# A graph network on one core: gathers from the raw input at the start, part of the second layer prepared inside the loop, index loads ahead, and one gathered tile in 96 fetched row by row by SyncE

## The chip, the cores and the metric

One core of one Trainium2 chip runs the whole kernel. The metric is device time in microseconds, the median of several runs. Engines are named as in the profile: PE (TensorE matmul) with PEld (its weight load), DVE (VectorE), ACT (ScalarE), POOL (GpSimd) and SP (SyncE). SP and POOL issue the DMAs.

## The reference

There are 3125 nodes with 32 features and 103,125 edges sorted by destination. Both layers are "x + message passing of relu(layernorm(x))".

```
h = max(layernorm(x), 0)
w = silu(silu(edge_radial @ W1 + b1) @ W2 + b2) @ W3 + b3      # 256 weights per edge, four 8x8 matrices
m0 = ALPHA * ((hs[src]*sh0) @ W00 + dot(hv[src], sh1) @ W110 / sqrt(3))
m1 = ALPHA * (hs[src] outer sh1 by W01 + (hv[src]*sh0) by W10)
x = x + (self part of h) + segment_sum([m0, m1], dst) / 4
h = max(layernorm(x), 0)
x = x + segment_sum(h[src], dst) / max(in-degree, 1)
```

## The kernel before

**Tiling.** Edges are cut into tiles of 128 and groups of TG = 8 tiles: GROUPS = 101 groups, 806 tiles with edges. Nodes lie in BLOCKS = 25 blocks of 128. One group is a step of a software pipeline: every engine runs its own loop `every_group` (four steps a turn, groups 1 to 96; groups 0 and 97 to 100 are written out), and the engines meet through semaphores alone.

**Preamble.** SP loads x, weights, the first groups and the index tables (L297 to L312). DVE normalizes x in 25 blocks (L705 to L724), and SP stores h to the DRAM table `h_table` (L312). DVE then builds tables and tests the edge list (L750 to L786), and the verdict `dense` (L788) chooses between the fast branch (L968, taken here) and a general one. PE and ACT meanwhile compute the self part into `agg_t`.

**Gathers.** POOL waits until h is stored. Then it issues one indirect DMA per tile (L364), which fetches the 128 source rows of a tile from `h_table` into `h_src`, a ring of four groups. For group g+4 it waits for that group's indices and until DVE (L816, semaphore `hv_sh1_ready`) and ACT (L628, `scaled_ready`) have read group g. SP loads for group g+4 the radial features (L290), indices (L292) and edge attributes (L293), all three behind waits on `layer1_ready`, `scaled_ready` and `terms_ready` of group g.

**A step g.** PE computes edge weights (L440, L447), adds up the messages of group g-1 (`aggregate`, L470), runs the two small layers of group g+1 (L399, L403), turns the sums of g-1 (L478), and counts (source, destination) pairs with one-hot matmuls (L460) for the second layer: `counts` is a matrix of node by node counts. ACT runs the silus (L577, L582), copies counts (L637, L640), builds one-hots (L611, L618), and prepares group g+1 from the gathered rows (L625, L628). DVE, in its order of issue: loads six registers (L251) and copies places of g+1 (L796); one-hots (L804); products of half 0 (L841, L846); sums (L859, L866); products of half 1, where L841 waits for PE's L470; reductions (L881, L882); one-hots of g+1; adds the turned sums (L890); and last the first work on the gathered rows of g+1 (L816, L825). A turn of DVE's loop lies behind L825 of every fourth step.

**End.** After layer0_done PE turns `agg_t` into blocks (L534), 9 and then 16. ACT copies them (L680, L681), and DVE normalizes and splits each part (L705 to L718, L1015 to L1017). PE multiplies the counts with the parts: 225 matmuls for the first 9 blocks, 400 for the other 16 (L549). DVE divides and adds in four banks (L1031 to L1037), and SP stores each bank (L345, L347).

```
HALVES = ((0, 9), (9, BLOCKS))
def gather(slot, use, tiles):                     # POOL
    pool.wait_ge(idx_landed[slot], 16 * use)
    for t in range(tiles):
        nc.gpsimd.indirect_dma_start(h_src[:, slot, t, :], None, h_table, ...)
if wait:                                          # SP, load of group g+4
    sp.wait_ge(layer1_ready, g - 3)
    sp.wait_ge(scaled_ready, g - 3)
    sp.wait_ge(terms_ready, 2 * g - 6)
```

## Time and profile before

| | |
|---|---|
| median of 3 runs | 1101.85 us (1101.73 to 1102.12) |
| the profiled execution | 1102.56 us |
| its span in the trace | 1100.7 us |
| PE busy | 937.4 us (85%) |
| DVE busy | 926.4 us (84%) |
| ACT busy | 737.6 us (67%) |
| POOL busy | 782.1 us (71%) |

The trace's times count from the start of the span. "Busy" leaves out register, branch and semaphore instructions. "Idle before, releaser" says what ended an engine's idle time; "issue" means that the profile shows nothing that it waited for, so that the engine's own sequencer was at work.

### The profile page before, as it was taken

The numbers are of one execution on the slowest core, as the hardware profiler recorded it, in microseconds if no ns is written. First come the engines' busy times: TensorE is split into PE (matmuls) and PEld (weight loads), VectorE is DVE, ScalarE is ACT, GpSimd is POOL, SyncE is SP. The second block draws the span as 40 slices with busy tenths as digits, with TensorE's granted clock in tenths as the row PEclk, the third lists the DMA queues.
The fourth block names the chain that finished last, engine by engine and source line by source line (L and its number), as shares of the span: only waits on it lengthen the run. The fifth ranks groups of instructions, "written<-read, shape, count | busy, mean of one in ns | idle before, by whom it ended". The sixth has DMA issues, their size and how long they took to land.

```text
span 1100.7 us, 26623 instructions
## 1 busy us (share of the span) xinstructions
PE 937.4 (85%) x5791; PEld 409.5 (37%) x5791; DVE 926.4 (84%) x2336; ACT 737.6 (67%) x3059; POOL 782.1 (71%) x813
## 2 busy tenths in 40 slices
PE   5888888888888888888888888888888888888857
PEld 2333333333333333333333333333333333333337
DVE  7788888888888888889888888888888888888865
ACT  4577677667667766766776676677677667767740
POOL 2777777777777777777777777777777777777700
PEclk9999999999999999999999999999999999999989
DMA  4011111111111111111111111111111111111101
GB/s 96 15 20 20 17 19 19 18 18 19 18 17 19 19 18 18 19 19 17 19 18 18 18 18 19 17 18 19 17 18 19 19 17 19 19 17 19 16 3 19
DMA packets 69132, 21.74 MB, mean 20 GB/s; under 512 B 53806, under 2 KB 67104, under 8 KB 69104
## 3 DMA queue, kind: packets, MB, share of 16 engines
q0 software_dynamic: 25792, 13.26, 8.2%
q1 hardware_dynamic: 43312, 8.15, 4.1%
q8 instruction: 13, 0.21, 0.1%
q14 instruction: 15, 0.12, 0.0%
HBM read 20.52 MB, written 0.81 MB: 19 GB/s over the span
## 4 chain that ended last, share of the span: by engine, by line
POOL 67%; issue 25%; PE 3%; DVE 2%; POOLq 1%; DMA 1%; ACT 1%; DVEq 0%; SPq 0%; ACTq 0%
POOL h_src L364 67%; PE ps L549 2%; DMA h_table<-counts 0%; DMA counts<-x 0%; POOLq L362 0%; PE ps L470 0%; DMA h_src<-h_table,idx_sb 0%; POOLq L370 0%; POOLq L361 0%; POOLq L274 0%; POOLq L65 0%; PE ps L447 0%; ACT lhs L628 0%; ACT hot L611 0%; DVE stat L705 0%
## 5 line engine op out<-in xcount | busy, mean ns | idle before, releaser
L364 POOL DMA_INDIRECT h_src<-h_table,idx_sb x806 | 781.3, 969 | 262.8 <-issue 245.3
L470 PE MATMUL ps<-work,hot 128*40 128x344 f32 x1616 | 274.8, 459 | 1.3 <-ACT hot L618 0.4
L841 DVE TENSOR_TENSOR work<-ps,lhs 128x768 f32<-128x768 f32 x202 | 192.4, 952 | 27.9 <-PE ps L470 27.1
L447 PE MATMUL ps<-w_sb,y 64*128 64x256 f32 x1616 | 209.4, 379 | 0.0
L611 ACT ACTIVATE hot<-iota_w,cur 128x40 f32<-128x40 f32 x808 | 200.1, 329 | 0.0
L460 PE MATMUL ps<-hot 128*128 128x300 f16 x808 | 156.0, 295 | 47.1 <-ACT shared L640 46.2
L846 DVE TENSOR_TENSOR work<-ps,lhs 128x768 f32<-128x768 f32 x202 | 191.0, 945 | 0.0
L628 ACT ACTIVATE lhs<-h_src,sh_sb 128x32 f32<-128x32 f32 x808 | 181.9, 307 | 0.0
L582 ACT ACTIVATE y<-ps,b_sb 128x256 f32<-128x256 f32 x202 | 84.8, 471 | 119.8 <-PE ps L403 119.8
L637 ACT CAST counts<-ps 128x275 f32 x404 | 161.2, 399 | 5.5 <-PE ps L460 4.1
L447 PEld LDWEIGHTS ps<-w_sb,y 64*128 64x128 f32 x1616 | 155.1, 190 | 15.6
L804 DVE TENSOR_TENSOR hot<-iota_k,key_table 128x1200 f16<-128x1200 f16 x202 | 156.4, 774 | 0.0
L470 PEld LDWEIGHTS ps<-work,hot 128*40 128x40 f32 x1616 | 89.1, 116 | 133.8 <-issue 112.5
L625 ACT COPY lhs<-h_src 128x64 f32<-128x64 f32 x101 | 24.7, 244 | 169.9 <-DMA h_src<-h_table,idx_sb 169.9
L399 PE MATMUL ps<-packed 16*128 16x512 f32 x202 | 114.1, 644 | 6.8 <-DMA packed<-rad 6.8
L460 PEld LDWEIGHTS ps<-hot 128*128 128x128 f16 x808 | 54.3, 97 | 173.5 <-ACT shared L640 149.8
L403 PE MATMUL ps<-y,w_sb 128*128 128x512 f32 x202 | 114.6, 649 | 3.5 <-ACT y L577 3.5
L875 DVE TENSOR_TENSOR counts<-counts,shared 128x25 f16 x404 | 103.9, 257 | 0.8 <-ACT shared L640 0.4
L796 DVE CAST cur<-place_table 128x8 f32 (+1 forms) x101 | 21.1, 209 | 94.7 <-issue 94.7
L478 PE MATMUL ps<-ident_w,agg_sb 128*32 128x40 f32 x202 | 23.4, 197 | 89.3 <-DVE agg_sb L882 89.3
L804 DVE TENSOR_TENSOR hot<-iota_a,lane_table 128x512 f16<-128x512 f16 x202 | 86.0, 426 | 0.6 <-issue 0.5
L859 DVE TENSOR_REDUCE t<-work 128x32 f32<-128x256 f32 x202 | 82.8, 410 | 0.0
(108 smaller groups left out, 734.7 us busy)
## 6 DMA issues: line engine op xcount, KB each, us to landing
h_src<-h_table,idx_sb POOLq DMA_INDIRECT x806
packed<-rad SPq DMA_DIRECT2D x101, 32.0 KB
idx_sb<-src SPq DMA_DIRECT2D x101, 4.0 KB
sh_sb<-sh SPq DMA_DIRECT2D x101, 16.0 KB
counts<-src SPq DMA_DIRECT2D x1, 404.0 KB, 3.4
counts<-dst SPq DMA_DIRECT2D x1, 404.0 KB, 4.0
counts<-first SPq DMA_DIRECT2D x1, 404.0 KB, 5.2
h_table<-counts SPq DMA_DIRECT2D x1, 400.0 KB, 5.2
```

The lines of the kernel that those rows point to most:

```text
L364: nc.gpsimd.indirect_dma_start(h_src[:, slot, t, :], None, h_table, bass.IndirectOffsetOnAxis(ap=idx_sb[:, slot, t:t + 1], axis=0)).then_i ...
L399: nc.tensor.matmul(mlp_ps, w1_sb, rad_sb[:, slot, :], start=True, stop=True).then_inc(layer1_ready, 1)
L403: nc.tensor.matmul(mlp_ps, w2_sb[:, :], y2[:, slot % 2, :], start=True, stop=True).then_inc(layer2_ready, 1)
L447: m = nc.tensor.matmul(tpw_ps[:, half, t * NTP:(t + 1) * NTP], y2[q, slot % 2, edges:edges + P], w3_sb[q, :], start=False, stop=(k == 1))
L460: m = nc.tensor.matmul(cnt_ps[:, pair % 2, :], oh_a[:, half, t % TH, :], oh_k[:, half, t % TH, :], start=(t % 2 == 0), stop=(t % 2 == 1))
L470: m = nc.tensor.matmul(agg_ps[t % 2 * UPPER:t % 2 * UPPER + WG, :], oh_w[:, t, :], terms[:, t, 0:MV], start=(t < 2), stop=(t >= TG - 2))
L611: m = nc.scalar.activation(oh_w[:, t, :], iota_w[:, :], ACT.Abs, scale=-1.0, bias=cur[:, slot % 4, t:t + 1])
L628: m = nc.scalar.activation(lhs[:, slot % 2, t, 0, :], h_src[:, slot, t, :], ACT.Copy, scale=sh_sb[:, slot, t, 0:1])
L637: nc.scalar.copy(counts[:, :, bass.ds(base + 1, WT - 1)], window[:, :, 1:WT]).then_inc(counts_written, 1)
L804: nc.vector.tensor_tensor(to[:, half, :, :].rearrange("p t (m d) -> p t m d", d=2), iota[:, :].rearrange("p (m d) -> p m d", d=2).unsqueez ...
L841: nc.vector.tensor_tensor(terms[:, ts, VEC:ROW].rearrange("p t (k w u) -> p t k w u", k=3, w=MUL), w[:, :, 0:192].rearrange("p t (k w u) - ...
L846: nc.vector.tensor_tensor(vec_terms[:, ts, :, 0:64], w[:, :, 192:256].unsqueeze(2).to_broadcast((P, TH, 3, 64)), lhs_v[:, slot % 2, ts, :] ...
```

## The change

- **Early gathers.** POOL gathers groups 0 and 1 (RAW = 2) from the input x, not from h, as soon as their indices have landed. These index loads are the first DMAs of SP. DVE normalizes the 16 gathered tiles itself (12 chained steps of `layer_norm`, the last in four pieces) after the verdict, ahead of the main branch. From group 2 on POOL waits for h_table as before.
- **Finished blocks.** After step SPLIT = 72 the loop of PE, ACT and DVE is broken once. Destinations being sorted, the first EB = 16 blocks are complete then (a new test checks it). PE turns them, DVE normalizes and splits them (`finish(0)`), ACT takes their root, each inside the loop. At the end only 9 blocks are normalized, PE starts on the 400 matmuls of the 16 blocks as soon as it has turned the 9, turns the 16 once more for the final sum, and does the last 225. ACT's copies of x move behind the second normalization, and the final addition is two instructions a bank.
- **Indices ahead.** SP's wait for `terms_ready` no longer stands ahead of the index load.
- **Row by row.** In each of CYCLES = 8 cycles of 12 groups, tile 7 of the last group's slot 3 isn't gathered by POOL. SP loads its 128 node numbers into registers, 12 at a time, and issues one 128-byte DMA a row into `row_tile`, then one DMA from there into `h_src`, waits for it, and counts `row_tiles_ready`. POOL issues 8 gathers fewer; ACT and DVE wait for one more semaphore in every fourth step.
- **Loops and branches.** Every engine's loop is now nested (8 cycles of 3 turns of four steps), POOL's is one of 12 groups, SP's as well. The general branch comes first in the code and the fast one is the Else. The ring for POOL's descriptors is half as large.

```diff
-HALVES = ((0, 9), (9, BLOCKS))
+EB = 16
+ROOTS = 3
+HALVES = ((0, EB), (EB, BLOCKS))
+SPLIT_ROUNDS = 18
+SPLIT = 4 * SPLIT_ROUNDS
 LOW = 2048.0
 EARLY = 19
 EPS = 1e-5
+CYCLE = 12
+CYCLES = (GROUPS - 5) // CYCLE
+ROWS_AT_ONCE = 12
+RAW = 2
+RAW_VARIANCE, RAW_STEPS = 6, 12

 C_MSG = (2.0 * MUL) ** -0.5 / 16.0 ** 0.5
 C_VEC = C_MSG / 3.0 ** 0.5
 C_SELF = MUL ** -0.5


...
-
-        def every_group(eng, step):
-
+        CENTRED_STEP = 3
+
+        row_tiles = [0, 1]
+
+        def every_group(eng, step, split=None, step_after=None):
+
+            inner = CYCLE // 4
+
+            def cycles(of, start, end):
+
+                with eng.Fori(start, end) as i:
+                    row_tiles[0] = i
+                    with eng.Fori(0, inner) as j:
+                        row_tiles[1] = j + 1
+                        for k in range(1, 5):
+                            of(CYCLE * i + 4 * j + k, k % 4, inner * i + j + 1 + k // 4, False, False)
             step(0, 0, 1, True, False)
-            rounds = (GROUPS - 2) // 4
-            with eng.Fori(0, rounds) as i:
-                for k in range(1, 5):
-                    step(4 * i + k, k % 4, i + 1 + k // 4, False, False)
-            for g in range(4 * rounds + 1, GROUPS):
+            if split:
+                cycles(step, 0, SPLIT // CYCLE)
+                split()
+                cycles(step_after or step, SPLIT // CYCLE, CYCLES)
+            else:
+                cycles(step, 0, CYCLES)
+            row_tiles[:] = CYCLES, 1
+            for g in range(CYCLE * CYCLES + 1, GROUPS):
                 step(g, g % 4, g // 4 + 1, False, g == GROUPS - 1)

         def bases_of(engine, pair, n):
@@ -252,8 +291,10 @@
...
-        def landed(g, use):
-
+        def landed(g, slot, use):
+
+            if slot == 3:
+                return 16 * (TG * CYCLE // 4 - 1) * row_tiles[0] + 16 * TG * row_tiles[1]
             filled = isinstance(g, int) and g == GROUPS - 1
             return 16 * TG * use - (16 * EMPTY if filled else 0)

...
+            def load_indices(g, slot):
+                sp.dma_start(idx_sb[:, slot, :], src[:, bass.ds(g * TG, TG)]).then_inc(idx_landed[slot], 16)
+
             def load(g, slot, wait):

                 if wait:
+                    sp.wait_ge(scaled_ready, g - 3)
+                    load_indices(g, slot)
                     sp.wait_ge(layer1_ready, g - 3)
-                    sp.wait_ge(scaled_ready, g - 3)
-                    sp.wait_ge(terms_ready, 2 * g - 6)
                 sp.dma_start(rad_sb[:, slot, :], rad[bass.ds(g, 1), :, :].rearrange("a p n -> (a p) n")
                              ).then_inc(rad_landed[slot], 16)
-                sp.dma_start(idx_sb[:, slot, :], src[:, bass.ds(g * TG, TG)]).then_inc(idx_landed[slot], 16)
+                if wait:
+                    sp.wait_ge(terms_ready, 2 * g - 6)
+                elif g >= RAW:
+                    load_indices(g, slot)
                 sp.dma_start(sh_sb[:, slot, :, :], sh[bass.ds(g, 1), :, :].rearrange("a p (t c) -> (a p) t c", c=4)
                              ).then_inc(sh_landed[slot], 16)
...
-                load(g + 4, slot, True)
-            loads(0, 0, 1, True, False)
-            rounds = (GROUPS - 6) // 4
-            with sp.Fori(0, rounds) as i:
-                for k in range(1, 5):
-                    loads(4 * i + k, k % 4, i + 1, False, False)
-            for g in range(4 * rounds + 1, GROUPS - 4):
-                loads(g, g % 4, 1, False, True)
+            sp.sem_inc(row_tiles_ready, 1)
+            sp.wait_ge(row_list_landed, 16)
+            sp.wait_ge(h_stored, 16)
+
+            def fetch_rows(cycle, start, end):
+
+                nodes_of = nc.values_load_multi_w_load_instructions(
+                    row_sb[0:1, bass.ds(cycle * P + start, end - start)], engines=[mybir.EngineType.SP], min_val=0,
+                    max_val=N - 1, skip_runtime_bounds_check_because="sources are node numbers")[1]
+                for k, node in enumerate(nodes_of):
+                    sp.dma_start(row_tile[start + k:start + k + 1, :], h_table[bass.ds(node, 1), :]).then_inc(rows_fetched, 16)
+
+            load(4, 0, True)
+            with sp.Fori(0, CYCLES) as i:
+                for k in range(1, CYCLE):
+                    load(CYCLE * i + k + 4, k % 4, True)
+                    fetch_rows(i, (k - 1) * ROWS_AT_ONCE, min(k * ROWS_AT_ONCE, P))
+                target = CYCLE * i + CYCLE + 3
+                load(target + 1, 0, True)
+                sp.wait_ge(hv_sh1_ready, target - 3)
+                sp.wait_ge(rows_fetched, 16 * P * i + 16 * P)
+                sp.dma_start(h_src[:, 3, TG - 1, :], row_tile[:, :]).then_inc(row_tile_copied, 16)
+                sp.wait_ge(row_tile_copied, 16 * i + 16)
+                sp.sem_inc(row_tiles_ready, 1)
             with sp.If(general(sp)):
                 sp.wait_ge(messages_stored, 16 * GROUPS)
                 sp.wait_ge(ones_ready, 1)
...
-            pool.wait_ge(h_stored, 16)
-
-            def gather(slot, use, tiles):
+
+            def gather(slot, use, tiles, first_step):
                 pool.wait_ge(idx_landed[slot], 16 * use)
+                if first_step and slot == RAW:
+                    pool.wait_ge(h_stored, 16)
                 pool.sem_inc(gathers_start, 1)
                 for t in range(tiles):
+                    to, table = h_src[:, slot, t, :], h_table
+                    if first_step and slot < RAW:
+                        to, table = raw[0][:, slot * TG + t, :], x
                     nc.gpsimd.indirect_dma_start(
-                        h_src[:, slot, t, :], None, h_table,
+                        to, None, table,
                         bass.IndirectOffsetOnAxis(ap=idx_sb[:, slot, t:t + 1], axis=0)).then_inc(sources_landed[slot], 16)

             def fetch_sources(g, slot, use, first_step, last):
                 if not first_step:
                     pool.wait_ge(hv_sh1_ready, g - 3)
                     pool.wait_ge(scaled_ready, g - 3)
-                gather(slot, use, TG - EMPTY if last else TG)
-
-            fetch_groups(pool, fetch_sources)
+                gather(slot, use, TG - EMPTY if last else TG, first_step)
+
+            for g in range(4):
+                fetch_sources(g, g, 1, True, False)
+            with pool.Fori(0, CYCLES) as i:
+                for k in range(4, CYCLE + 4):
+                    pool.wait_ge(hv_sh1_ready, CYCLE * i + k - 3)
+                    pool.wait_ge(scaled_ready, CYCLE * i + k - 3)
+                    gather(k % 4, 3 * i + k // 4 + 1, TG - 1 if k == CYCLE + 3 else TG, False)
+            for g in range(CYCLES * CYCLE + 4, GROUPS):
+                fetch_sources(g, g % 4, g // 4 + 1, False, g == GROUPS - 1)
             with pool.If(general(pool)):
                 nc.gpsimd.iota(iota_all, pattern=[[1, ACOLS]], base=0, channel_multiplier=0,
                                allow_small_or_imprecise_dtypes=True).then_inc(iota_all_ready, 1)
@@ -392,8 +468,10 @@

         @block.tensor
         def _(pe):
-            def layer1(g, slot, use, first_of_all=False):
+            def layer1(g, slot, use, first_of_all=False, early_done=False):
...
+            def turn_blocks(to, b0, b1):
+
+                for b in range(b0, b1):
+                    m = nc.tensor.transpose(to[:, b - b0, :], agg_t[:, b * P:(b + 1) * P], ident_w[0:F, 0:F])
+                m.then_inc(x1_ready, 1)
+
+            def turn_early():
+                pe.wait_ge(aggregate_added, SPLIT + 1)
+                pe.wait_ge(silu2_ready, 2 * SPLIT + 4)
+                turn_blocks(turned_ps[0], *HALVES[0])
+
+            def step_after(g, slot, use, first_step, last):
+                step(g, slot, use, first_step, last, early_done=True)
+
+            def step(g, slot, use, first_step, last, early_done=False):

                 weights(g, slot, 0, first_step)
                 if not first_step:
                     aggregate(g - 1, 0)
                 if not last:
...
+            def second_layer(part):
+
+                k0, k1 = HALVES[part]
+                pe.wait_ge(parts_ready, part + 1)
+                for b in (*range(BLOCKS - 2), BLOCKS - 1, BLOCKS - 2):
+                    cols = min(P, N - b * P)
+                    closes = part == 1 and (b % BB == BB - 1 or b == BLOCKS - 2)
+                    for k in range(k0, k1):
+                        m = nc.tensor.matmul(result_ps(b)[0:cols], counts[:, k, b * P:b * P + cols],
+                                             parts[part][:, k - k0, :], start=(b % BB == 0 and k == 0),
+                                             stop=(closes and k == BLOCKS - 1))
+                    if closes:
+                        m.then_inc(sums_ready, 1)
+
+            with pe.If(general(pe)):
                 every_group(pe, only_weights)
...
+            with pe.Else():
+                every_group(pe, step, turn_early, step_after)
+                aggregate(GROUPS - 1, 0)
+                aggregate(GROUPS - 1, 1)
+                turn(GROUPS - 1)
+                pe.wait_ge(layer0_done, 1)
+                turn_blocks(turned_ps[1], *HALVES[1])
+                second_layer(0)
+                turn_blocks(again_ps, *HALVES[0])
+                second_layer(1)

         @block.scalar
         def _(act):
@@ -601,6 +690,9 @@
...
+            def root_of(k):
+                b0, b1 = HALVES[k]
+                nc.scalar.activation(checks[:, 10 + k:11 + k], checks[:, 9:10], ACT.Sqrt)
+                act.wait_ge(second_step, k * HALF_STEPS + VARIANCE_STEP - 1)
+                nc.scalar.activation(stat[:, 1, b0:b1], stat[:, 3, b0:b1], ACT.Sqrt).then_inc(root_ready, 1)
+
+            def early_root():
+                root_of(0)
+
+            with act.If(general(act)):
                 every_group(act, only_silu)
                 act.wait_ge(messages_stored, 16 * GROUPS)
-            nc.scalar.activation(checks[:, 9:10], checks[:, 8:9], ACT.Sqrt)
-            for k, (b0, b1) in enumerate(HALVES):
-                act.wait_ge(x1_ready, k + 1)
-                turned = nodes(ps[:, k, 0:(b1 - b0) * F])
-                nc.scalar.copy(x_1[:, b0:b1, 0:MUL], turned[:, :, 0:MUL])
-                nc.scalar.copy(x_1[:, b0:b1, MUL:F].rearrange("p b (w i) -> p b i w", i=3),
-                               turned[:, :, MUL:F].rearrange("p b (i w) -> p b i w", i=3)).then_inc(x1_copied, 1)
-            for k, (b0, b1) in enumerate(HALVES):
-                act.wait_ge(second_step, k * HALF_STEPS + VARIANCE_STEP - 1)
-                nc.scalar.activation(stat[:, 1, b0:b1], stat[:, 3, b0:b1], ACT.Sqrt).then_inc(root_ready, 1)
+                root_of(0)
+            with act.Else():
+                every_group(act, step, early_root)
+            root_of(1)
+            act.wait_ge(h1_ready, 2)
...
+            n_raw = [0]
+
+            def follow(ins):
+                n_raw[0] += 1
+                ins.then_inc(raw_step, 1)
+                dve.wait_ge(raw_step, n_raw[0])
+            for g in range(RAW):
+                dve.wait_ge(sources_landed[g], landed(g, g, 1))
+            layer_norm(raw[0], h_src[:, 0:RAW, :, :].rearrange("p s t f -> p (s t) f"), raw[1], raw[2], raw_stat, follow, 2,
...
+            def finish(half):
+
+                b0, b1 = HALVES[half]
+                n = b1 - b0
+                n_second[0] = half * HALF_STEPS
+                of, h, sq, put = turned_ps[half], h_parts[half][:, :, :], sq_parts[half], parts[half]
+                dve.wait_ge(x1_ready, half + 1)
+                layer_norm(of, h, h, sq, stat[:, :, b0:b1], then, half + ROOTS, 0, n)
+                dve.sem_inc(h1_ready, 1)
+                then(nc.vector.tensor_copy(put[:, :, 0:F], h))
...
+            def finish_early():
+                dve.wait_ge(counts_ready, 4 * SPLIT + 4)
+                finish(0)
+                dve.wait_ge(parts_ready, 1)
+
...
+                every_group(dve, step, finish_early)
+                bases = bases_of(mybir.EngineType.DVE, 4 * GROUPS - 4, 4)
+                for pair in (2, 3):
+                    add_shared(GROUPS - 1, pair, bases[pair])
+                reduce_aggregate(GROUPS - 1)
+                add_aggregate(GROUPS - 1, bases[0])
+                dve.wait_ge(aggregate_added, GROUPS + 1)
+                dve.wait_ge(shared_added, 4 * GROUPS)
+                dve.wait_ge(counts_written, 4 * GROUPS)
+                dve.sem_inc(layer0_done, 1)
+                ones_late()
+                finish(1)

```

## Rows read from the trace of the kernel before

**Rows 1.** the page, its chain that ended last
```profile
POOL 67%; issue 25%; PE 3%; DVE 2%; POOLq 1%; DMA 1%; ACT 1%; DVEq 0%; SPq 0%; ACTq 0%
```

**Rows 2.** waits of the whole span: us in total, times, longest
```profile
POOL h_src L364 <- issue: 245.3, 805, 0.3
ACT lhs L625 <- DMA h_src<-h_table,idx_sb: 169.9, 99, 2.4
```

**Rows 3.** waits of DVE from 75.42 to 1039.86 us, 95 steps
```profile
DVE cur L796 <- issue: 91.0, 95, 1.8
DVE work L841 <- PE ps L470: 22.0, 66, 0.8
```

**Rows 4.** POOL in order of time: start, duration, idle before
```profile
19.08 1.09 POOL L364 DMA_INDIRECT h_src<-h_table,idx_sb  x1 [17.55 <-DMA h_table<-counts]
...
21.79 1.77 POOL L364 DMA_INDIRECT h_src<-h_table,idx_sb  x1 [0.30 <-issue]
...
1044.67 0.94 POOL L364 DMA_INDIRECT h_src<-h_table,idx_sb  x1 [0.30 <-issue]
```

**Rows 5.** busy time of steps 2 and 3: length, PE, PEld, DVE, ACT, POOL
```profile
55.97:65.68 9.71, 8.54 (x52) 3.75 (x50) 8.67 (x23) 6.69 (x29) 7.58 (x8) 1.00 0.13 22
65.68:75.42 9.74, 8.90 (x54) 3.77 (x52) 8.73 (x23) 6.56 (x29) 7.30 (x9) 1.00 0.12 18
```

**Rows 6.** DVE in order of time, register loads at two step tops
```profile
67.34 0.17 DVE L796 CAST cur<-place_table 128x8 f32 x1 [0.81 <-issue]
...
616.00 0.40 DVE L796 CAST cur<-place_table 128x8 f32 x1 [1.42 <-issue]
```

**Rows 7.** DVE in order of time, start of the main branch
```profile
32.70 0.34 DVE L972 MEMSET ps<- 128x344 f32 x1 [1.46 <-issue]
...
33.99 0.36 DVE L816 TENSOR_TENSOR hv_sh<-h_src,sh_sb 128x192 f32<-128x192 f32 x1
```

**Rows 8.** SP in order of time: preamble and one step of the loop
```profile
0.94 0.46 SPq L297 DMA_DIRECT2D counts<-x  x1
...
8.72 0.44 SPq L305 DMA_DIRECT2D counts<-b  x1
...
18.76 3.77 SPq L318 DMA_DIRECT2D b_rows<-counts  x6
...
593.92 0.33 SPq L290 DMA_DIRECT2D packed<-rad  x1
594.44 0.33 SPq L292 DMA_DIRECT2D idx_sb<-src  x1
```

**Rows 9.** DVE in order of time from the last group to the end
```profile
1052.00 0.37 DVE L816 TENSOR_TENSOR hv_sh<-h_src,sh_sb 128x192 f32<-128x192 f32 x1
...
1063.88 0.18 DVE L890 TENSOR_TENSOR packed<-packed,ps 32x40 f32 x1 [0.51 <-PE ps L478]
1067.20 0.08 DVE L1010 MEMSET hot<- 128x25 f16 x1 [3.14 <-issue]
...
1074.75 0.68 DVE L705 TENSOR_REDUCE stat<-work 128x16 f32<-128x512 f32 x1
...
1081.54 0.43 DVE L1017 TENSOR_SCALAR hot<-work 128x512 f16<-128x512 f32 x1
1087.24 0.39 DVE L1031 TENSOR_SCALAR work<-ps 128x224 f32<-128x224 f32 x1 [5.27 <-PE ps L549]
...
1090.83 0.39 DVE L1031 TENSOR_SCALAR work<-ps 128x224 f32<-128x224 f32 x1 [1.79 <-PE ps L549]
...
1097.81 0.29 DVE L1037 TENSOR_TENSOR work<-work 128x128 f32<-128x128 f32 x1
```

**Rows 10.** groups of the whole span by line
```profile
L549 PE MATMUL ps<-hot,counts 128*128 128x65 f16 (+1 forms) x625 | 21.8, 198 | 4.8 <-DVE hot L1017 4.8
...
L534 PE MATMUL ps<-ident_w,packed 32*128 32x32 f32 x25 | 2.8, 286 | 3.6 <-issue 3.6
...
L724 DVE SCALAR_TENSOR_TENSOR counts<-counts,stat 128x200 f32<-128x200 f32 x4 | 1.4, 410 | 0.0
```

186 lines of the change are left out of this document (93 added, 93 removed).

## The prediction

> **What bounds the kernel now.** I read the chain that ended last, then the waits, then the order of time on POOL and DVE. The chain is two thirds POOL [rows 1]. The waits say the same from both sides: POOL waits 805 times for nothing but its own 0.30 us of issue, while ACT stands before nearly every group until the gathered rows land, 169.9/99 = 1.7 us a time [rows 2]. A normal gather costs 0.94 + 0.30 = 1.25 us, so eight cost 10.0, and POOL works without a pause from 19.08 to 1045.61 [rows 4]. That looks like a kernel in which each microsecond taken from POOL is a microsecond won.
>
> The reader should now look at DVE. Over 95 steps from 75.42 to 1039.86 a step takes 10.15 us. In it DVE has two kinds of idle time [rows 3]: 91.0 us before L796, which is the register load that it does itself, and 22.0 us of waiting for PE, or 0.23 a step. Only the second can go away when rows come earlier. So DVE's own pace is 10.15 - 0.23 = 9.92. A second reading: in steps 2 and 3, when DVE was behind the gathers, it needed 9.71 and 9.74 us [rows 5]; a turn of the loop, once in four steps, adds 1.42 - 0.81 = 0.61 us before L796 [rows 6], which makes 9.73 + 0.15 = 9.88. I take 9.90. **DVE is only 0.25 us a step behind POOL as the bound.** POOL can be made faster by any amount, and the loop gains 25 us at most.
>
> **Early gathers, and what they cost DVE.** POOL now starts when the first indices have landed: issue at 0.8, some 2.2 us to land (an estimate from x, issued at 0.94 [rows 8]) and 0.9 to the first gather, so about 3.9 instead of 19.08: POOL is 15.2 us earlier. But DVE doesn't start earlier. Its first work on rows, at 33.99, came when its preamble was over [rows 7], not when rows were there. To this come:
> - two index loads issued ahead of x, 0.46 each [rows 8]: 0.9;
> - four tiny instructions: 0.2;
> - the normalization of 16 tiles by DVE. The same chain for 16 blocks, with three more steps, took 1074.75 to 1081.97, 7.2 us; less 1.6 for the three (0.43 for the last of them) is 5.6 [rows 9]. The last step in four pieces costs 0.3 more (1.4 for 25 blocks [rows 10]). Together 5.9, all of it on the path;
> - the jump into the Else. The fall into the fast branch cost 1.46 [rows 7]; the jump over the general branch at the end cost 3.14 [rows 9]. The far jump now comes at the start instead: 3.1, between 0 and 3.5.
>
> DVE's first work moves to 33.99 + 0.9 + 0.2 + 5.9 + 3.1 = 44.1. POOL's first 16 gathers end near 28 and hide behind the preamble; the cover is about 4 us.
>
> The first two steps took 55.97 - 33.99 = 22.0; less one wait for rows, 1.7, they take 20.3: third group at 64.4.
>
> **The loop.** 98 steps at 9.90, plus what nested loops cost. Addresses and wait values are now formed from two counters, and every fourth step has one more wait. That work stands partly in the gap before L796. I can bound it only by that gap: 0 to 0.3 a step. A few more register operations are nearest to the bottom: 0.05. So 98 x 9.95 = 975.1, to 1039.5.
>
> **The break after step 72.** DVE does the chain of 15 steps for 16 blocks inside the loop: 7.2 us [rows 9], plus 0.8 for ACT's function table and the entry into a second loop (estimate, 0.3 to 2.3). DVE is the bound, so nothing hides it: 8.0, to 1047.5. For POOL it would be hidden by the ring of four groups.
>
> **The row-by-row tiles.** POOL saves 8 x 1.25 = 10 us: its last gather ends at 1045.6 - 15.2 - 10.0 = 1020.4, some 27 us before DVE wants group 100 at 1047.5. I therefore give the 10 us a worth of nothing. SP must pay: in a cycle of 12 groups, 119 us long at 9.95, it issues 36 loads at 0.52 [rows 8] = 18.7, 11 register loads of up to 0.81 (DVE's [rows 6]) = 8.9, the copy with its wait, about 3, and 128 rows. Nearest to a row, from HBM into one partition, is L305 with 0.44 [rows 8]; in the loop an issue is shorter and has 0.19 of address work behind it (0.52 - 0.33), so about 0.55: 70 us, together 101 of 119. It fits. Between its loads SP is busy with rows for some 7 us, so indices for group g+4 can come that much later; POOL's lead covers it. The index load ahead of `terms_ready` gains nothing, since POOL never waited for indices [rows 2].
>
> **The tail.** From L816 of the last group to the end of L890: 1064.06 - 1052.00 = 12.1, unchanged, to 1059.6. Then, counted from there: PE starts after 0.4 and turns 9 blocks at 2.8/25 = 0.11 [rows 10], 1.4; 400 matmuls at 3.59/112 = 0.032 (a bank before took 1090.83 - 1087.24 [rows 9]), to 14.2; 16 turns, to 16.0; 225 matmuls, to 23.2; the last bank on DVE with the one ahead of it, 2.6, to 25.8. DVE's normalization of 9 blocks lies beside the 400 matmuls. Before, this stretch was 1098.10 - 1064.06 = 34.0; it loses the 3.1 jump and 5 us of normalization. Result stores: 2.6 as before.
>
> **Sum:** 1059.6 + 25.8 + 2.6 = 1088.0 of span, against 1100.7. The profiled execution was 1.86 longer than its span and 0.7 above the median, so **1089 us** by the median. The change moves POOL by 25 us and the kernel by 13.
>
> **A rule that speaks against the early gathers.** First the rows: the third gather, beside DVE's preamble, took 1.77 us, not 0.94 [rows 4]. The Trainium skill has a reason for it in SBUF — State Buffer, "SBUF: two separate sides": while DVE runs an operation in a two-port mode, GpSimd can't write the descriptors of its DMAs. By that rule all 16 early gathers, now beside the preamble, could be slow ones; the trace agrees for some of them.
>
> **Rivals.**
> - *Early gathers late.* If all 16 take 1.77 + 0.30, they end at 3.9 + 33.1 = 37.0, land at 38.4, and DVE, free at 35.1, waits 3.3 us: 1092. Chance 0.06.
> - *POOL stays the bound.* DVE would shed more than the 0.23 when rows are early. Then L816 of the last group comes 6.4 after the last gather's end, as before: 1026.8 + 12.1 + 25.8 + 2.6 + 1.2 = 1068. Against it: steps 2 and 3, where DVE did not wait at all. Chance 0.12; only here do SP's rows pay.
> - *Loop bookkeeping.* At 0.20 a step instead of 0.05: +15, 1104, hardly a change. For it: the gap before L796 is all sequencer time. Chance 0.12.
> - *SP is the bound: slower.* The six copies of one partition at L318 took 3.77/6 = 0.63 each, back to back [rows 8]; with 0.19 of address work a row takes up to 0.82. SP needs 30.6 + 128p a cycle; it decides from p = 0.69 on, where that is 119. At p = 0.76 it is 128, so 8 x 9 = 70 us more: 1159. POOL, ACT and PE would all wait for loads. Chance 0.12.
>
> **How the numbers follow.** My case has 0.58, and by its bounds (jump, bookkeeping, break, half a tenth on the step) reaches 1078 to 1100. The range 1066 to 1106 takes in all but SP as the bound. A measurement can tell 0.2%, some 2.2 us. Faster: my case but for 0.03, the late gathers, POOL: 0.73. Within 0.2%: 0.03 and half of the bookkeeping, 0.09. Slower: the other half and SP, 0.18.
>
> **What would show it.** Right: ACT's wait for gathered rows nearly gone from the loop and POOL waiting for DVE's or ACT's reading of the ring, or for indices; DVE's step at 9.9 to 10.0 with no wait for PE; L816 first at 44; one hole of 8 us after step 72 that POOL doesn't share; PE's second layer in two runs with 16 turns between. Wrong: ACT still waiting 1.7 us a group (POOL is the bound), SP busy all through with POOL waiting for indices (SP is), or the gap before L796 grown past 1.0.

## The result and the profile after

The changed kernel takes **1095.31 us** (median of four runs, 1094.25 to 1095.89); beside it the kernel before took 1101.79. The ratio is 0.9945, 95% interval 0.9932 to 0.9957. The forecast was 1089. The profiled execution took 1095.86 with a span of 1093.9, where the forecast had 1088.0.

The chain that ended last, and below it the waits of the whole span (us in total, times, longest), which answer to [rows 1] and [rows 2]:

```profile
DVE 44%; issue 27%; PE 15%; DVEq 13%; ACT 1%; DMA 0%; ACTq 0%; SPq 0%
```

```profile
POOL h_src L432 <- issue: 233.9, 767, 0.3
ACT y L671 <- PE ps L481: 146.0, 100, 2.2
ACT y L666 <- PE ps L477: 134.4, 91, 4.0
DVE cur L909 <- issue: 93.8, 93, 1.8
POOL h_src L432 <- DMA idx_sb<-src: 5.0, 6, 3.5
DVE work L956 <- PE ps L548: 3.9, 5, 1.5
```

POOL was 67% of the chain and is gone from it. ACT no longer waits for gathered rows at all: its 169.9 us of that have become waits for PE, which DVE paces. DVE's wait for PE in the loop has shrunk from 22.0 to about 4. Most of what is left of DVE's idle time there is its own register load. So the bound moved from POOL to DVE, as forecast.

DVE in order of time, the start of the main branch (start, duration, idle before), which answers to [rows 7]:

```profile
31.80 0.69 DVE L806 TENSOR_REDUCE work<-work 128x16 f32<-128x512 f32 x1
36.23 0.25 DVE L813 RECIPROCAL work<-work 128x16 f32<-128x16 f32 x1 [1.16 <-ACT work L694]
42.74 0.34 DVE L1140 MEMSET ps<- 128x344 f32 x1 [4.41 <-issue]
44.03 0.37 DVE L931 TENSOR_TENSOR hv_sh<-h_src,sh_sb 128x192 f32<-128x192 f32 x1
63.10 0.38 DVE L931 TENSOR_TENSOR hv_sh<-h_src,sh_sb 128x192 f32<-128x192 f32 x1
```

Normalization takes 31.80 to 38.33, 6.5 us, 1.2 of them before L813 for ACT. Then come 4.41 us in which nothing runs (1.46 before): that is the jump over the general branch. First work on rows starts at 44.03 (forecast 44.1), the third group at 63.10 (64.4).

The break after step 72, DVE in order of time:

```profile
775.04 0.36 DVE L931 TENSOR_TENSOR hv_sh<-h_src,sh_sb 128x192 f32<-128x192 f32 x1
...
775.98 0.69 DVE L806 TENSOR_REDUCE stat<-ps 128x16 f32<-128x512 f32 x1
...
782.76 0.43 DVE L1101 TENSOR_SCALAR parts_early<-hot 128x512 f16<-128x512 f32 x1
784.85 0.17 DVE L909 CAST cur<-place_table 128x8 f32 x1 [1.66 <-ACT hot L710]
...
800.59 0.96 DVE L956 TENSOR_TENSOR work<-ps,lhs 128x768 f32<-128x768 f32 x1 [1.47 <-PE ps L548]
...
804.98 0.37 DVE L931 TENSOR_TENSOR hv_sh<-h_src,sh_sb 128x192 f32<-128x192 f32 x1
```

The chain of 15 steps takes 775.98 to 783.19, the 7.2 us of the forecast. Then 1.66 us of idle time pass before L909, and in the next step L956 waits 1.47 for PE. PE in order of time beside it:

```profile
774.55 1.31 PE L584 MATMUL ps<-ident_w,packed 32*128 32x32 f32 x16 [1.08 <-DVE packed L1005]
...
790.36 0.31 PE L556 MATMUL ps<-ident_w,agg_sb 128*32 128x40 f32 x2 [5.40 <-DVE agg_sb L997]
```

POOL in order of time: the first gather, the one long wait, the last gather, to set beside [rows 4]:

```profile
3.40 1.09 POOL L432 DMA_INDIRECT work<-x,idx_sb  x1 [2.08 <-DMA idx_sb<-src]
...
72.88 0.94 POOL L432 DMA_INDIRECT h_src<-h_table,idx_sb  x1 [3.50 <-DMA idx_sb<-src]
...
1035.96 1.53 POOL L432 DMA_INDIRECT h_src<-h_table,idx_sb  x1 [0.30 <-issue]
```

POOL starts 15.7 us earlier and issues 8 gathers fewer, but ends at 1037.5, only 8 us earlier. It still hardly pauses.

SP in order of time, one pass of its loop, to set beside [rows 8]:

```profile
595.62 0.35 SPq L340 DMA_DIRECT2D sh_sb<-sh  x1
597.20 5.16 SPq L380 DMA_DIRECT2D row_tile<-h_table  x12
...
605.47 0.35 SPq L340 DMA_DIRECT2D sh_sb<-sh  x1
```

Twelve rows take 5.16 us, 0.43 each. Before L340 SP waits for DVE, 259.7 us in 97 times over the span, so it isn't the bound.

The end, DVE in order of time, which answers to [rows 9]:

```profile
1053.07 0.36 DVE L931 TENSOR_TENSOR hv_sh<-h_src,sh_sb 128x192 f32<-128x192 f32 x1
...
1064.94 0.18 DVE L1005 TENSOR_TENSOR packed<-packed,ps 32x40 f32 x1 [0.51 <-PE ps L556]
1065.37 0.07 DVE L1104 MEMSET hot<- 128x9 f16 x1 [0.25 <-DVE packed L1005]
...
1083.92 0.39 DVE L1163 TENSOR_SCALAR work<-ps 128x224 f32<-128x224 f32 x1 [11.82 <-PE ps L620]
...
1090.98 0.26 DVE L1173 TENSOR_TENSOR work<-work 128x96 f32<-128x96 f32 x1
```

**Where the time went.** By the first work on rows of each group: up to the third group the changed kernel is 63.10 - 55.97 = 7.1 us later. From there to the last group it takes 990.0 us instead of 996.0, 6.1 less. From there to the end it takes 40.8 instead of 48.7, 7.9 less, and 2.9 of these are the jump, which only moved to the start. The sum is 6.8 us of span. In the loop 71 steps (63.10 to 775.04) run at 10.03 us, against 10.15, which is 8.5 us; the 25 steps behind the break gain 6.9 more, 3.8 of them in the last three; the two steps at the break give 9.3 back (29.9 instead of 20.6).

### The profile page after: what moved, and what is told of

It reads as the page before. It is cut to its first block, busy times and chain, and to the rows that moved or that the text cites. A ratio compares the mean times of both kernels' runs of the same rounds, so it can differ in the third digit from the quotient of the medians.

```text
span 1093.9 us, 30007 instructions
## 1 busy us (share of the span) xinstructions
PE 930.4 (85%) x5807; PEld 421.0 (38%) x5807; DVE 929.2 (85%) x2358; ACT 737.1 (67%) x3068; POOL 788.5 (72%) x804
## 4 chain that ended last, share of the span: by engine, by line
DVE 44%; issue 27%; PE 15%; DVEq 13%; ACT 1%; DMA 0%; ACTq 0%; SPq 0%
DVE hot L917 9%; DVE work L956 8%; DVE counts L990 8%; DVEq L290 6%; DVE t L974 5%; DVE agg_sb L997 3%; PE ps L548 3%; DVE hv_sh L931 3%; PE ps L525 2%; PE ps L556 2%; PE ps L538 2%; PE ps L477 2%; PE ps L620 2%; DVEq L990 1%; DVE work L981 1%
## 5 line engine op out<-in xcount | busy, mean ns | idle before, releaser
L432 POOL DMA_INDIRECT h_src<-h_table,idx_sb x782 | 768.6, 983 | 241.7 <-issue 233.9
L548 PE MATMUL ps<-work,hot 128*40 128x344 f32 x1616 | 276.3, 462 | 1.6 <-ACT hot L710 0.4
L525 PE MATMUL ps<-w_sb,y 64*128 64x256 f32 x1616 | 213.2, 384 | 0.0
L956 DVE TENSOR_TENSOR work<-ps,lhs 128x768 f32<-128x768 f32 x202 | 192.3, 952 | 4.0 <-PE ps L548 3.9
L525 PEld LDWEIGHTS ps<-w_sb,y 64*128 64x128 f32 x1616 | 157.4, 193 | 16.5
L666 ACT ACTIVATE y<-ps,b_sb 128x512 f32<-128x512 f32 x101 | 69.4, 687 | 136.4 <-PE ps L477 134.4
L538 PE MATMUL ps<-hot 128*128 128x300 f16 x808 | 140.2, 295 | 3.6 <-ACT shared L736 1.5
L548 PEld LDWEIGHTS ps<-work,hot 128*40 128x40 f32 x1616 | 88.9, 117 | 135.9 <-issue 114.4
L556 PE MATMUL ps<-ident_w,agg_sb 128*32 128x40 f32 x202 | 23.5, 197 | 131.6 <-DVE agg_sb L997 131.6
L909 DVE CAST cur<-place_table 128x8 f32 (+1 forms) x101 | 19.4, 192 | 99.8 <-issue 93.8
L538 PEld LDWEIGHTS ps<-hot 128*128 128x128 f16 x808 | 62.5, 98 | 106.5 <-issue 76.6
L556 PEld LDWEIGHTS ps<-ident_w,agg_sb 128*32 128x32 f32 x202 | 14.1, 107 | 211.9 <-issue 211.9
L518 PE MATMUL ps<-b_rows,ones_bf 64*128 64x512 bf16 x404 | 80.1, 393 | 8.4 <-issue 7.4
```

What stands on the lines that cost most here:

```text
L432: nc.gpsimd.indirect_dma_start(to, None, table, bass.IndirectOffsetOnAxis(ap=idx_sb[:, slot, t:t + 1], axis=0)).then_inc(sources_landed[sl ...
L525: m = nc.tensor.matmul(tpw_ps[:, half, t * NTP:(t + 1) * NTP], y2[q, slot % 2, edges:edges + P], w3_sb[q, :], start=False, stop=(k == 1))
L538: m = nc.tensor.matmul(cnt_ps[:, pair % 2, :], oh_a[:, half, t % TH, :], oh_k[:, half, t % TH, :], start=(t % 2 == 0), stop=(t % 2 == 1))
L548: m = nc.tensor.matmul(agg_ps[t % 2 * UPPER:t % 2 * UPPER + WG, :], oh_w[:, t, :], terms[:, t, 0:MV], start=(t < 2), stop=(t >= TG - 2))
L956: nc.vector.tensor_tensor(terms[:, ts, VEC:ROW].rearrange("p t (k w u) -> p t k w u", k=3, w=MUL), w[:, :, 0:192].rearrange("p t (k w u) - ...
```

## The experiments

Each batch ran with the kernel before on the same chip, and only ratios to it are compared. Below, hv(n) is the start of DVE's first work on the rows of group n.

**First batch: what SP's rows and the nested loops cost.**

```diff
# e1_no_rows
-                    fetch_rows(i, (k - 1) * ROWS_AT_ONCE, min(k * ROWS_AT_ONCE, P))
-                    gather(k % 4, 3 * i + k // 4 + 1, TG - 1 if k == CYCLE + 3 else TG, False)
+                    gather(k % 4, 3 * i + k // 4 + 1, TG, False)
-                if slot == 3:
-                    dve.wait_ge(row_tiles_ready, row_tiles[0] + 1)      # and ACT's
# e2_flat_loops: e1, and
-                with eng.Fori(start, end) as i: ... with eng.Fori(0, inner) as j:
+                with eng.Fori(inner * start, inner * end) as i:
+                    for k in range(1, 5):
+                        of(4 * i + k, k % 4, i + 1 + k // 4, False, False)
```

> The changed kernel without the row-by-row tiles: POOL gathers all 806 tiles again, SP fetches no rows, the waits of every fourth step are plain again; nested loops, early gathers, break and branches stay. If DVE is the bound (A), the 10 us that POOL gets back cost little: in the changed kernel POOL finished each group at least 9.1 us before DVE read it (closest just ahead of the break), DVE needs about 2, and 6 x 1.25 = 7.5 us are added by then. So about the same, 1093 to 1096, or up to 2 us less since DVE's slot-3 waits are plain again. If POOL is the bound (B), 10 us more: 1105.

> As the kernel without row tiles, and besides the loops of PE, ACT and DVE are flat again (one loop of four steps a turn, 18 turns, the break, 6 turns). A: nesting costs DVE about 0.1 us a step, so up to 10 us less, 1085; but POOL, which now gathers everything at 10.1 us a group, becomes the bound ahead of the break, so 2 to 6 us are the likelier: 1089 to 1093. B: no difference to the kernel with nested loops.

Measured: e1 0.9919 (0.9904 to 0.9934), e2 0.9897 (0.9881 to 0.9914); neither is slower than the changed kernel (0.9945, from another batch: it did not run in this one). Steps that cross a turn and the one behind it, in the changed kernel and in e1 (length, then PE's busy time, granted clock, DMA share, GB/s):

```profile
333.05:343.55 10.50, 8.92 (x54) 1.00 0.12 19
343.55:353.41 9.86, 8.66 (x53) 1.00 0.12 18
353.41:363.14 9.73, 8.52 (x52) 1.00 0.12 19
```

```profile
331.89:342.39 10.50, 8.88 (x54) 1.00 0.13 18
342.39:352.06 9.67, 8.48 (x52) 1.00 0.13 17
```

The step that works up to slot 3 (the second row of each) is 0.2 us longer with the rows and their waits. With flat loops (e2) the turn's step falls from 10.50 to 10.3. But in e1 ACT waits for gathered rows again:

```profile
ACT lhs L710 <- DMA h_src<-h_table,idx_sb: 55.4, 33, 2.3
```

POOL is 42% of e1's chain, and none of the changed kernel's. So the rows do take POOL out of the path, and what they and the nesting add to DVE's step is about as much.

**A loop of 12 steps on DVE, and no first normalization.** e3 writes DVE's inner loop out, so it turns once in 12 steps. e4 leaves out the layer norm of the first 2048 edges' sources and takes their raw features.

> The changed kernel, with DVE's loop alone written out to 12 steps a turn (one turn in 12 steps in place of three, no inner loop); row tiles stay. A: two turns in three go, each worth about 0.75 us before L909 and 0.13 in the step behind it, 16 x 0.9 = 14 us; POOL has 7 us of lead left to give before the break, so the loop gains 8 to 14 and the time is 1082 to 1088. B: nothing, or slower if a longer loop must be fetched anew: 1095 to 1100.

> The changed kernel without DVE's normalization of the 16 early tiles: raw rows of x are taken as if they were h for the first two groups, ACT's first root goes too. Leaves out the layer norm of the first 2048 edges. A: DVE starts its first step 6.5 us earlier (31.80 to 38.33 in the trace), and all of it reaches the end: 1088.5. B: no gain, since POOL's gathers start and run as before: 1095.

e3 gave 0.9946 (0.9932 to 0.996), no gain. Plain steps were as short as forecast, but each turn has one pause of near 4 us, so that DVE's pauses before its register loads add up to as much as before (100 us). At five of the six turns outside of the break TensorE's granted clock falls, there and in the next step:

```profile
293.06:305.88 12.82, 9.27 (x50) 0.85 0.14 22
305.88:317.81 11.93, 11.14 (x60) 0.87 0.12 18
```

The second of these steps holds PE busy for 11.14 us instead of 8.7: the same matmuls at the lower clock. e4 gave 0.9894 (0.9873 to 0.9915). hv(0) came 6.5 us earlier than in the changed kernel, at 37.54, but the third group at 61.75, only 1.4 earlier. PE's own jump had not ended:

```profile
40.09 0.61 PE L518 MATMUL ps<-b_rows,ones_bf 64*128 64x512 bf16 x2 [4.99 <-issue]
```

DVE then waited for PE, twice 2.6 us. Up to the third group the 6.5 us of normalization are mostly cover for a jump that PE makes as well. The ratio is lower than that explains: 0.9894 against 0.9945 would be 5.6 us, while in the profiled executions the span is 2.6 shorter. Without the changed kernel in this batch it isn't shown how much of it is e4's own.

**Second batch: the jump and the break.**

```diff
# e5_dense_first, on PE, ACT and DVE
-            with dve.If(general(dve)):
-                (the general branch)
-            with dve.Else():
+            with dve.If(dense(dve)):
                 (the fast branch)
+            with dve.Else():
+                (the general branch)
# e6_no_break, and e7_no_break_dense_first as both together
-EB = 16
+EB = 9
-                every_group(dve, step, finish_early)
+                every_group(dve, step)
...
                 dve.sem_inc(layer0_done, 1)
+                finish(0)
```

> The changed kernel itself, unedited, so that the three other kernels are compared with it on the same chip. Every theory: ratio to the kernel before 0.994 to 0.996, hv(0) (first work on rows) near 44, the break steps 73 and 74 together near 30 us.

> The branch that is taken is laid out first on PE, ACT and DVE, so the far jump comes at the end of the program. Theory A (DVE is the bound, and the jump was only moved from the end to the start): the issue gap of DVE before its first work on rows goes from 4.41 to 1.5 us, and the first aggregation no longer finds PE late, so hv(0) comes at 41 and hv(2) at 60 to 61; the jump at the end lies beside PE's second layer, for whose first bank DVE waits over 10 us anyway. 3 us less than the changed kernel, 4 if PE's clock at the start is better: about 1092. Theory B (POOL's gathers bound the loop): POOL's first gathers don't move, so nothing: 1095. A third outcome, that the jump costs as much at the end: 1095 with hv(0) at 41.

> The normalization and turning of blocks 9 to 24 and of 0 to 8 all come after the last group; the loop is not broken. Theory A (DVE is the bound): the hole of some 10 us after step 72 goes; of it 5 to 6 us come back at the end (9 blocks' normalization and turns ahead of PE's first matmul; the chain of the other 16 lies beside the 225 matmuls). 4 to 5 us less than the changed kernel: about 1091. Theory B (POOL is the bound, and hides the break): the loop ends when it did, and the end is 5 to 6 us longer: 1101.

> e5_dense_first and e6_no_break together. Theory A: the gains add up, 7 to 9 us less than the changed kernel: 1087. Theory B: 1101. If POOL becomes the bound once DVE has shed these, the gathers' lead over DVE shrinks to nothing ahead of the last groups and the gain stops at about 5: 1090.

Measured: e0 0.9945 (0.9921 to 0.9969), e5 0.988 (0.9846 to 0.9915), e6 0.993 (0.9905 to 0.9955), e7 0.9869 (0.9836 to 0.9902). The forecast for e5 was 3 to 4 us under the changed kernel; it is 7 by this batch and 3.6 by the fifth, where the 0.9945 is that of the earlier batches. In e5 hv(0) comes at 40.57 and the jump at the end costs nothing, since DVE waits there for PE anyway (DVE in order of time):

```profile
40.57 0.36 DVE L931 TENSOR_TENSOR hv_sh<-h_src,sh_sb 128x192 f32<-128x192 f32 x1
...
1057.30 0.18 DVE L1005 TENSOR_TENSOR packed<-packed,ps 32x40 f32 x1 [0.51 <-PE ps L556]
1057.73 0.07 DVE L1104 MEMSET hot<- 128x9 f16 x1 [0.25 <-DVE packed L1005]
...
1074.91 0.39 DVE L1163 TENSOR_SCALAR work<-ps 128x224 f32<-128x224 f32 x1 [10.70 <-PE ps L620]
```

hv(100) to the end is 39.4 in e5 and 46.8 in both kernels without the break, so the break saves 7.4 us at the end; in e16, the same kernel as e5, it is 41.8, so 5.0. hv(73) to hv(75) is 28.8 us in e5 and 20.7 in e7 (30.2 and 20.7 in e0 and e6): it costs 8.1 to 9.5 in the loop. The break is worth nothing that these runs can tell. In e7, with DVE relieved, ACT waits again for gathered rows, 24.3 us in 17 times, and POOL's L432 is 13% of the chain: POOL's last gather ends at 1037.5 in both, and hv(100) follows at 1041.2. At hv(75) e7 is 6.5 us ahead of e5, at hv(100) only 4.2, and its end is 7.4 us longer.

**Third batch: DVE without most of its register loads, and no early gathers.**

```diff
# e9_one_load: e5, and once a turn
-                    bases = bases_of(mybir.EngineType.DVE, 4 * g - 4, 6)
+                        if k == 0:
+                            held[0] = bases_of(mybir.EngineType.DVE, 4 * g - 4, 18)
+                    bases = held[0][4 * k:4 * k + 6]
# e8_one_load_no_rows: e9 with e1's edit
# e10_one_load_rows_every_8: e9, and
-CYCLE = 12
-ROWS_AT_ONCE = 12
+CYCLE = 8
+ROWS_AT_ONCE = 19
# e11_no_early_gathers: the changed kernel, and
-                if first_step and slot == RAW:
+                if first_step and slot == 0:
                     pool.wait_ge(h_stored, 16)
-                    if first_step and slot < RAW:
-                        to, table = raw[0][:, slot * TG + t, :], x
-            layer_norm(raw[0], ...)
```

> e5_dense_first, and DVE loads the registers of four steps at once (18 values once a turn, 6 a step before), so three of its four stalls of some 0.9 us a turn go. Theory A2: DVE alone would take 9.95 - 0.65 = 9.3 us a step and end 60 us earlier; POOL, whose 798 gathers take 1034 us without a pause, ends at 1037.5 as in every run so far, and hv(100) comes 4 us behind: 1041.5, 4 us earlier than in e5_dense_first. DVE then waits for gathered rows, and the hole of the break is hidden by POOL's lead. 1086. Theory B2: 50 us less, 1040. If the register load costs by the value and not by the load: 1090, no change.

> As e9_one_load, and without SP's rows: POOL gathers all 806 tiles, so its last gather ends 8 x 1.29 = 10 us later than with rows, near 1048. Theory A2 (DVE and POOL lie within 0.1 us a step of each other; the one that is not relieved sets the end): POOL is now the bound, hv(100) comes 4 to 5 us after the last gather, near 1052, and the whole is 10 us longer than e9_one_load: about 1093. Theory B2 (POOL was never near, DVE alone decides): the same as e9_one_load, far below 1080, which needs POOL's gathers to become shorter than the 1.29 us that they took so far.

> e9_one_load, with SP's tile of rows once in 8 groups instead of 12: POOL gathers 794 tiles. SP has 128 x 0.41 + 8 x 2 + 7 = 76 us of work in a cycle of 8 groups, 80 us long: it fits, barely. Theory A2: POOL's last gather ends 4 x 1.29 = 5 us earlier than in e9_one_load, near 1032.5, and the whole is 5 us shorter: about 1081. If SP becomes the bound instead, POOL waits for indices and the whole is longer than e9_one_load.

> The changed kernel without its early gathers and the normalization of the first 16 tiles: POOL starts at 19 as before the change. Theory A2: hv(0) at 37.5 and hv(2) near 60 (no normalization, but rows late for group 1 or 2), then DVE's own pace until POOL's lack of lead shows: POOL ends at 1037.5 + 15.5 = 1053 and hv(100) comes 5 us behind, at 1058, 5 us later than in the changed kernel: about 1100. Theory B2 (DVE alone decides): hv(100) moves with hv(2), 3 us earlier than in the changed kernel: 1092.

e9 is slower, 1.0084 (1.0064 to 1.0104), and e8 alike, 1.0103 (1.0078 to 1.0128): both theories missed. DVE's pause before L909 became one of 2.18 us a turn, TensorE's clock fell for 3.4 us at 22 of the 23 turns outside of the break, and DVE waited 69.4 us for PE's L548. e10 took 1.155 (1.1526 to 1.1575) times the time before: SP is the bound, as its chain shows:

```profile
by line: SPq L380 33.3%; issue 21.5%; SPq L376 20.5%; SPq L326 3.1%; SPq L340 2.9%; SPq L334 2.9%; PE ps L548 1.8%; PE ps L620 1.6%; DMA h_src<-row_tile 1.5%; PE ps L525 1.2%; PE ps L538 0.7%; PE ps L477 0.5%; DMA counts<-first 0.4%; PE ps 
```

L380 are the rows and L376 the register loads, which I had counted at 1 us. SP in order of time:

```profile
416.86 0.35 SPq L340 DMA_DIRECT2D sh_sb<-sh  x1
421.56 7.73 SPq L380 DMA_DIRECT2D row_tile<-h_table  x19
```

Between the issue at L340 and the first row lie 421.56 - 417.21 = 4.35 us, most of it the load of 19 values; in the changed kernel the gap ahead of 12 values is 1.23. Not every load of 19 is so long: of the 72 in the trace 48 take 4.0 us and 24 take 1.8. The 24 are those that start at value 0 or 76 of the 128; the others start at 19, 38, 57 or 95. Every load of 12 starts at a multiple of four and takes 0.9. So the start may be the cause, but no run changed it alone. This is the rival "SP is the bound" come true at a cycle of 8 groups.

e11 gave 0.997 (0.9956 to 0.9984). POOL starts at 19.76, hv(0) comes at 37.57, the third group at 64.37, and ACT waits for rows 34 times (55.0 us). hv(100) is 3.5 us later than in the changed kernel. This is nearer to theory A2 (1100) than to B2 (1092). By the ratios the early gathers are worth some 3 us, but the two intervals touch, and in e0, a second execution of the changed kernel, hv(100) is only 0.8 us earlier than in e11. So a gain is likely and not shown.

**Fourth batch: fewer loads without the long pause.** e12 loads 14 values for three steps and 6 for the fourth; e13 adds e1's edit; e14 is e2 with the fast branch first.

> e5_dense_first, and DVE loads the registers of three steps at once (14 values at the turn of the loop, then 6 for the fourth step), so two of its four stalls of some 0.9 us a turn go, and no load takes more than 16 values: in e9_one_load and e10 the loads of 18 and 19 values took 2.2 us (with the turn) and 3.2 us, against 0.92 for 12 values on SP. Theory A3 (DVE and POOL lie close together, and PE behind both: its clock falls when a pause of DVE is long): the pause at the turn stays at 1.5, PE keeps its clock, DVE's own step falls by 0.4 to 9.55, and POOL becomes the bound: last gather ends at 1037.5, hv(100) at 1041.5, four us earlier than in e5_dense_first: about 1086, ratio 0.985. Theory B3 (DVE alone, POOL would follow): 40 us less, 1050. Theory C3 (any pause that is rarer and longer than before halves PE's clock): half-clock stretches at most turns, as in e9_one_load, 1100 or more.

> As e12_two_loads, and POOL gathers all 806 tiles, without SP's rows. Theory A3: POOL's last gather 10 us later, near 1047 to 1050, and the whole about 10 us longer than e12_two_loads: 1096. This is the only place where the rows of SP would be worth their 10 us. Theory B3: no difference from e12_two_loads. Theory C3: both near 1110 and alike.

> e2_flat_loops (early gathers and the break, no rows, loops that aren't nested) with the branch taken laid out first: the far jump out of the start. If DVE still decides: 3 to 7 us less than e2_flat_loops as e5_dense_first had, ratio 0.983, about 1083. If POOL decides (its last gather of 806 ends at 1045 to 1048, hv(100) 4 us behind, 39.5 to the end): 1089 to 1092, ratio 0.989.

e12 1.0105 (1.0074 to 1.0136), e13 1.0095 (1.0065 to 1.0125), e14 0.9945 (0.9925 to 0.9965). Theory C3 holds for e12 and e13. POOL wasn't the bound in e12: its last gather ended at 1043.3, 17 us ahead of hv(100). Both forecasts for e14, 0.983 and 0.989, were missed.

**Fifth batch: the pause alone.**

```diff
# e15_longer_pause: e5, and
-                    bases = bases_of(mybir.EngineType.DVE, 4 * g - 4, 6)
+                    n = 14 if slot == 1 and not isinstance(g, int) else 6
+                    bases = bases_of(mybir.EngineType.DVE, 4 * g - 4, n)[:6]
```

> e5_dense_first with one edit: at the turn of the loop DVE loads 14 values instead of 6, and uses none of the eight more; the other three steps load 6 as before, so nothing is saved. The pause at the turn is 1.32 - 0.81 = 0.5 us longer (durations of the two loads in e12_two_loads). If only DVE's own time counts: 24 x 0.5 = 12 us more than e5_dense_first, 1102, and few half-clock stretches. If the length of DVE's pause is what lets TensorE's clock fall (theory C3): half-clock stretches at most of the 24 turns as in e12_two_loads, each step behind a turn about 1 us longer, so 30 to 40 us more, 1120 to 1130. If in e12_two_loads the clock fell because DVE's other steps were faster and PE late for that: few half-clock stretches here.

> e5_dense_first once more, unedited, on one chip with e15 and e17. Ratio 0.988 again if its gain over the changed kernel (0.9945) is not the chip's: about 1089.

> e14_dense_flat_no_rows once more, unedited, on one chip with e16. If rows and nesting together are worth nothing: equal to e16 within 0.3%. If the rows are worth POOL's last stretch (hv(100) 3.4 us behind the last gather in e14): 3 to 6 us longer than e16.

e15 1.0128 (1.0113 to 1.0143), e16 0.9912 (0.9897 to 0.9926), e17 0.9919 (0.9905 to 0.9933). The same two steps, behind a turn, first in e5, then in e15 (columns as above):

```profile
329.44:339.94 10.50, 8.91 (x54) 1.00 0.10 19
339.94:349.80 9.86, 8.66 (x53) 1.00 0.10 18
```

```profile
337.93:348.94 11.01, 8.89 (x48) 0.90 0.11 19
348.94:359.92 10.98, 10.19 (x61) 0.95 0.10 17
```

and DVE's idle time in them, e5 and then e15:

```profile
331.71 0.41 DVE L909 CAST cur<-place_table 128x8 f32 x1 [1.43 <-issue]
```

```profile
340.71 0.17 DVE L909 CAST cur<-place_table 128x8 f32 x1 [1.94 <-issue]
...
355.54 0.96 DVE L956 TENSOR_TENSOR work<-ps,lhs 128x768 f32<-128x768 f32 x1 [1.04 <-PE ps L548]
```

PE in order of time in these steps, e5 and then e15:

```profile
337.23 0.23 PE L556 MATMUL ps<-ident_w,agg_sb 128*32 128x40 f32 x2 [1.55 <-DVE agg_sb L997]
```

```profile
346.27 0.23 PE L556 MATMUL ps<-ident_w,agg_sb 128*32 128x40 f32 x2 [2.11 <-DVE agg_sb L997]
```

The pause is 0.5 us longer, and the turn's step by as much, 10.50 to 11.01. But the step behind it grows too, from 9.86 to 10.98, because PE runs part of it at 1.2 instead of 2.4 GHz and DVE waits. From the third group to the last e15 takes 26.2 us more than e5 (24.3 more than e16), of which 24 x 0.5 = 12 are the pause. A pause of DVE at the turn that grows from 1.4 to 1.9 us costs twice its length. That lies between the two forecasts, 12 us and 30 to 40: the clock fell at 14 of 23 turns and not at nearly all. Nothing else was edited, so it isn't DVE's speed elsewhere that lets the clock fall. The length of the pause is not all that decides, though: at the six outer turns it is 2.25 us, and the clock fell at one of them; before L556 PE was idle for 1.9 to 2.1 us at turns of either kind, with a fall and without.

e16 and e17 are equal: with the jump out of the start, SP's rows and the nested loops are worth nothing against plain flat loops. They get there by different bounds. In e17 ACT waits for gathered rows 42 times, 67.6 us from 412 on; in e16 never. The chain of e17 that ended last:

```profile
POOL 47%; issue 23%; DVE 16%; PE 7%; DVEq 4%; ACT 1%; DMA 1%; POOLq 1%; SPq 0%; ACTq 0%
```

**The version that beats both:** the changed kernel with the fast branch laid out first (e5 0.988, e16 0.9912), with or without the break (e7 0.9869, interval 0.9836 to 0.9902). The runs don't tell these two apart, nor e17 from them, which has neither SP's rows nor nested loops.

## Why the prediction was wrong in size

The direction, the mechanism and the order of the gain's parts held; the gain was 6.5 us, not 13. In spans: forecast 1088.0, measured 1093.9, 5.9 more: 1.3 less at the start, 5.5 more in the loop ahead of the break, 2.0 at it, 0.8 in the 22 steps behind it, 1.4 less in the last three, 0.3 more at the end.

- **Start.** hv(0) came at 44.03 for 44.1, in part by luck: the normalization took 6.5 us for 5.9 and the jump 2.95 for 3.1, while the rest of the preamble grew by 0.6 instead of 1.1. The first two steps took 19.1, not 20.3: 1.2 us better. That PE makes the same jump was left out; it shows only when DVE is earlier (e4).
- **The loop, the step that failed.** "98 steps at 9.90, plus what nested loops cost ... nearest to the bottom: 0.05." A plain step is 9.73, as read from [rows 5]. What was mis-sized are the extras, by four sources: the nested turn costs 0.8 instead of 0.6 (e1 against e2: 10.50 and 10.3), the step up to slot 3 has 0.2 more for the rows' waits (9.86 against 9.67), every twelfth step 0.3 more for the outer turn (10.84), and two steps are about 1 us longer with TensorE at half clock (10.98 and 11.77). 71 steps at 10.03 instead of 9.95 are 5.5 us, the 22 behind the break at 9.99 are 0.8 more, the last three 1.4 less. The rival "loop bookkeeping" was half right: of its 0.20 a step the runs show some 0.1.
- **The break, the same step's second term.** Forecast 8.0; hv(73) to hv(75) took 29.9 us for the forecast's 27.9, so 2.0 more. The chain itself took the 7.2 forecast, and the first of the two steps 18.41, near the forecast. What was missing is a second effect of the hole: the next step took 11.52 instead of 9.9. PE was idle for 5.40 us before L556 at 790.36, its granted clock was half from 789.1 to 795.9, and L956 waits 1.47. (The clock was half from 775.4 to 778.8 as well, but that began ahead of the chain, behind PE's waits for DVE's last sums.) e6 and e7 show that the break then buys nothing.
- **End.** Right to 0.3: hv(100) to the end of L1005 12.05 for 12.1, then 26.1 for 25.8, then 2.7.
- **POOL.** The last gather came at 1037.5, not 1020.4. By the groups of the whole span a gather took 969 ns in the mean before and takes 983 in the loop now: 782 x 0.014 = 11 us. The 16 early ones take 1198, which is 16 x 0.23 = 4 more, and the waits for indices bring 3 more than an ordinary issue, most of it at 72.88. That is the 17. Why the gathers in the loop are slower was not tried; SP's rows aren't the reason, since a gather takes 983 in e2 and 982 in e17, which have none. The sign "POOL waiting for DVE's or ACT's reading of the ring" failed with it: POOL waited 2.7 us for DVE in all. So POOL is never far away: its last gather ends 16 us ahead of hv(100), and in e7 it needed 4. By these numbers DVE could shed 12 us in 98 steps, 0.12 a step, before POOL binds again (an estimate). The kernels in which POOL gathers all 806 tiles or starts late (e1, e2, e14, e17, e11) have ACT waiting for rows for 55 to 76 us, and e7 for 24.3; in e4, e5 and e16, which relieve DVE too, it waits 3 us at most. The sum wasn't hurt by it.
- **The rule on two sides.** The 16 gathers beside the preamble took 1198 ns in the mean, against 983 in the loop; three of them took 1.74 to 1.77. As the forecast had it, they ended at 27.15, before DVE asked for them. The Trainium skill (SBUF — State Buffer, "SBUF: two separate sides") says that GpSimd can't write a DMA's descriptors while DVE runs an operation in a two-port mode. The trace agrees in part: the gather at 8.53, beside L809 and L810, took 1.74, the one ahead of it, beside L807 and L808, 0.94. Which of DVE's operations run in such a mode no run here shows.
- **SP.** The rows took 0.41 to 0.43 each instead of 0.55, SP had room, and the forecast that they are worth nothing held (e16, e17).

Why a gain of 25 us for POOL became 6.5: DVE could shed only 0.12 us a step of 0.25 ahead of the break and 0.14 behind it, since the change itself put 0.12 on it, and with the last three steps that makes 15.4 us in all. The early gathers, the break and the jump put some 16 us on DVE's path (7.1 up to the third group, 9.3 at the break), where nothing hides them; 7.9 come back at the end.

What stays open: the split of the two TensorE half-clock steps in the changed kernel's loop (at 461 and 533) from chance, since other executions of like kernels have none to eight. And e14 against e17, the same kernel on the same chip in two batches, with 0.9945 and 0.9919: so much do two batches differ, and smaller differences between batches are not told here.

## What to carry to other kernels

- Before you relieve the engine in the chain, work out how much the second one gives: take its pace from steps in which it did not wait, and cost everything the change adds to it (loop turns, waits, chains moved into the loop) as if nothing hid it.
- A pause of one engine isn't just its length. If TensorE's clock falls over it, the following step pays again. Several short pauses can be cheaper than one long one: gathering four register loads into one removed 40 us of stalls and made the kernel 1.7% to 2% slower than e5 and e16.
- Where a branch is chosen at run time, lay the taken one out first, so that the far jump comes where DVE waits anyway.
